# One 4 KB run per partition for the reload of the expert results

## The diff under test

The two results of a token, and its four tiles, lie side by side: row `b*1024 + p*8 + k*4 + t` in place of `k*4096 + b*512 + t*128 + p`. One transfer reloads a batch, 512 KB, eight rows that follow one another for each partition. The batches' landing places are cut anew from the same two buffers, and the destination index advances by 1024 a batch. The scatters' number and row size, the additions and the stores stay.

```diff
-    pairs = (k * NTOK + t * 128 - T).reshape(1, -1) + p[:, None]
+
+    pairs = (k * QT + t - T * TOPK).reshape(1, -1) + QT * TOPK * p[:, None]
...
-        y_in = [[f[:, b * T:(b + 1) * T] for f in (pT_flat, vw_flat)] for b in range(B)]
+        y_in = [f[:, b * T * TOPK:(b + 1) * T * TOPK] for f in (pT_flat, vw_flat) for b in range(B // 2)]
...
-                for k in range(TOPK):
-                    lo = k * NTOK + b * T
-                    sp.dma_start(y_in[b][k].rearrange("p (t d) -> p t d", d=D),
-                                 y_dram[lo:lo + T, :].rearrange("(t p) d -> p t d", p=128)).then_inc(y_ld[b], 16)
+                lo = b * T * TOPK
+                sp.dma_start(y_in[b].rearrange("p (t d) -> p t d", d=D),
+                             y_dram[lo:lo + T * TOPK, :].rearrange("(p t) d -> p t d", p=128)).then_inc(y_ld[b], 16)
...
-                dve.tensor_scalar(d, d, T, None, ALU.add).then_inc(dve_x2n, 1)
+                dve.tensor_scalar(d, d, T * TOPK, None, ALU.add).then_inc(dve_x2n, 1)
...
-                dve.wait_ge(y_ld[b], 16 * TOPK)
+                dve.wait_ge(y_ld[b], 16)
...
-                link(dve.tensor_tensor(xb, xb, y_in[b][0], ALU.add))
-                dve.tensor_tensor(xb, xb, y_in[b][1], ALU.add).then_inc(dve_fin, 1)
+                link(dve.tensor_tensor(xb, xb, y_in[b][:, 0:T], ALU.add))
+                dve.tensor_tensor(xb, xb, y_in[b][:, T:2 * T], ALU.add).then_inc(dve_fin, 1)
```

## What the kernel has to compute

```python
x = x + attn(layernorm(x))                   # x: (8, 512, 128)
xf = layernorm(x).reshape(4096, 128)
topk_w, topk_idx = top_k(softmax(xf @ Wr), 2)
topk_w = topk_w / sum(topk_w)
gate = silu(einsum('th,ehi->tei', xf, Wg))
hidden = gate * einsum('th,ehi->tei', xf, Wu)
x = x + einsum('tei,eih,te->th', hidden, Wd, cw).reshape(8, 512, 128)   # cw: topk_w at topk_idx, else 0
```

## Where the time went without the edit

| what | us |
| --- | --- |
| time before, median of 3 runs (671.19 to 671.84) | 671.47 |
| profiled execution, its own time | 675.48 |
| its span | 673.5 |
| TensorE busy | 615.3 (91%) |
| VectorE busy | 512.2 (76%) |
| the reload's issues (L370), share of the chain | 2% |

### Its profile

How to read it: one execution, slowest core, us unless ns; L and a number is a source line. 1 busy time by engine, 2 the same in 40 slices (tenths; PEclk the granted TensorE clock), 3 DMA queues, 4 the chain that set the end, 5 groups by cost and what they waited for, 6 DMA issues and landing times.

```text
span 673.5 us, 14143 instructions
## 1 busy us (share of the span) xinstructions
PE 615.3 (91%) x4031; PEld 545.0 (81%) x4032; DVE 512.2 (76%) x1703; ACT 392.1 (58%) x1127; POOL 262.3 (39%) x246
## 2 busy tenths in 40 slices
PE   4999999999989999987999999999997999999930
PEld 3788788888878888876888888887897999999930
DVE  5787798888969888894889798899677555565625
ACT  3678567767656776764677568666643444444410
POOL 3764422352162235215312521622546544434420
PEclk9999999999989999998999999999998999999985
DMA  9127000000010000001000000101113222222239
GB/s 279 57 59 171 1 2 1 18 18 1 2 33 1 0 16 17 0 3 32 5 1 5 29 1 1 33 1 33 34 52 100 64 63 62 59 56 67 59 110 288
DMA packets 42163, 30.91 MB, mean 46 GB/s; under 512 B 5008, under 2 KB 39536, under 8 KB 42096
## 3 DMA queue, kind: packets, MB, share of 16 engines
q1 hardware_dynamic: 37456, 20.51, 11.9%
q0 software_dynamic: 4352, 8.99, 3.9%
q10 hardware_dynamic: 288, 0.66, 0.3%
HBM read 17.93 MB, written 12.21 MB: 45 GB/s over the span
## 4 chain that ended last, share of the span: by engine, by line
PE 56%; issue 17%; DVE 9%; POOL 6%; SPq 4%; DMA 3%; ACT 3%; POOLq 0%; DVEq 0%; ACTq 0%
PE bank L507 9%; PE bank L511 9%; PE bank L508 9%; PE bank L771 6%; PE bank L589 6%; PE bank L605 5%; PE bank L610 4%; POOL qT L406 4%; PE bank L760 3%; DVE pr L1068 3%; POOL xs_dram L395 2%; SPq L370 2%; PE bank L745 1%; ACT pr L856 1%; PE bank L570 1%
## 5 line engine op out<-in xcount | busy, mean ns | idle before, releaser
L406 POOL TENSOR_TENSOR qT<-qT_in,qT 128x512 fp32r<-128x512 f32 x64 | 85.1, 1330 | 217.6 <-ACT qT L851 216.0
L856 ACT ACTIVATE pr<-pr,nmax 128x128 f32<-128x128 f32 (+3 forms) x256 | 142.4, 559 | 38.1 <-DVE nmax L1055 36.0
L864 ACT COPY pT<-bank 128x128 f32<-128x128 f32 (+3 forms) x256 | 105.6, 423 | 82.8 <-PE bank L589 80.8
L1055 DVE CUSTOM_DVE_ANT_0 pr<-bank,cst 128x128 f32<-128x128 f32 (+3 forms) x256 | 117.3, 489 | 46.7 <-PE bank L511 41.4
L589 PE MATMUL bank<-cst,pr 128*128 128x128 f32 x640 | 104.0, 275 | 5.8 <-issue 5.5
L1068 DVE TENSOR_SCALAR pr<-pr,rinv 128x128 f32<-128x128 f32 (+3 forms) x256 | 102.1, 443 | 2.3
L482 POOL DMA_INDIRECT y_dram<-pr,wgu_in x72 | 69.5, 965 | 79.8 <-ACT pr L952 76.5
L605 PE MATMUL bank<-pT,vw 128*128 128x384 f32 (+2 forms) x384 | 94.8, 383 | 0.0
L589 PEld LDWEIGHTS bank<-cst,pr 128*128 128x128 f32 x640 | 78.9, 141 | 19.1 <-issue 9.1
L605 PEld LDWEIGHTS bank<-pT,vw 128*128 128x128 f32 x384 | 71.0, 190 | 24.1
L507 PE MATMUL bank<-kT,qT 128*128 128x256 f32 (+2 forms) x192 | 81.1, 422 | 1.5 <-POOL qT L406 1.1
(11 more groups left out here) (152 smaller groups left out, 1227.2 us busy)
## 6 DMA issues: line engine op xcount, KB each, us to landing
wgu_in<-xs_dram SPq DMA_DIRECT2D x72, 65.0 KB, 1.8
x_all<-L_attn_x SPq DMA_DIRECT2D x8, 256.0 KB, 5.3
pT<-y_dram SPq DMA_DIRECT2D x8, 256.0 KB, 5.2
vw<-y_dram SPq DMA_DIRECT2D x8, 256.0 KB, 5.3
out<-x_all SPq DMA_DIRECT2D x8, 256.0 KB, 4.8
wgu_in<-L_ffn_Wg SPq DMA_DIRECT2D x9, 176.0 KB, 2.3
wgu_in<-L_ffn_Wu SPq DMA_DIRECT2D x9, 176.0 KB, 2.5
wd_sb<-L_ffn_Wd SPq DMA_DIRECT2D x2, 576.0 KB, 6.2
```

The lines of the kernel that those rows point to most:

```text
L406: pool.tensor_tensor(qT[1][:, h % 2, :], qT_in[:, h % 2, :], qT[0][:, h % 2, :].bitcast(F32), ALU.subtract).then_inc(pool_ql, 1)
L856: act.activation(p, p, ACT.Exp, bias=nmax[:, h % 2, qt:qt + 1], scale=-1.0, accum_out=rsum[:, h % 2, qt:qt + 1]).then_inc(act_p, 1)
L864: act.copy(pT[:, h % 2, 0:qt + 1, qt * 128:(qt + 1) * 128], t_bank[qt % 2][:, 0:(qt + 1) * 128].rearrange("p (k q) -> p k q", q=128)).then ...
L1055: dve.tensor_tensor_reduce(out=pr[:, h % 2, PR[qt]:PR[qt + 1]], in0=s_bank[qt], in1=cst[:, C_MASK + T - w:C_MASK + T], scale=-SCALE, scala ...
```

## Measured

Faster: a run takes 0.64% less time than it did.

| what | before | after |
| --- | --- | --- |
| median, 20 runs each (us) | 674.81 | 668.48 |
| lowest to highest (us) | 670.11 to 678.0 | 666.45 to 680.76 |
| ratio after to before, 95% interval | | 0.9936 [0.9913, 0.9959] |
| profiled execution, its own time (us) | 675.48 | 673.26 |
| its span (us) | 673.5 | 671.3 |

The kernel became 0.64% faster. The ratio leaves out one disturbed run of the changed kernel, that of 680.76 us. It lies near the quotient of the means, 669.5 / 673.9, and not of the medians: the twenty times before fall into two groups, nine up to 672.24 us and eleven from 674.64 us on, and their median lies at the edge of the upper one. The three runs shown before the change are the first three of these twenty; all three lie in the lower group, with a median of 671.47 us.

What follows compares the result with a forecast made beforehand. The prediction took TensorE to set the pace in the tile loop and transfers to bound the reload at the end. Its sum was 671.5 - 3.5 us, a little more for 4 KB rows: 667.8 us, range 666.0 to 670.2 us.

Steps and rivals of the forecast that it cites:

- the transfers bound this stretch: Reloads at the kernel's end: bound by transfers, not VectorE or issue count; 4.19 MB at 290 GB/s need about 14.5 us.
- the additions follow the loads closely: Kernel's end: sixteen additions of 0.69 us take about 11.5 us behind the first landing, just as long as the loads.
- fewer transfers bring nothing: Reload at the kernel's end: the eight issues saved lie under the transfers and add nothing.
- The rate of 4 KB runs: Reload at the kernel's end: 380 GB/s in all, so 4.19 MB take 11.0 us, 3.5 us less.
- The rival, scatters slowed by rows that lie 4 KB apart: Last scatter's landing doubles from 2.23 us, reload stays at 290 GB/s: 673.7 us; slower was given 0.04.
- the level from which the sum started: Whole kernel before the change: taken as 671.5 us, from which the gain was subtracted.
- a little more: Reload at the kernel's end: an extra gain beyond 3.5 us for the larger share of 4 KB rows, bringing 667.8 us.

## Review

### Why the prediction was right in the mechanism and the gain, and wrong in the level

The main cause: the reload of 4.19 MB was bound by the transfers, and their rate goes with how long a run one packet moves. It rose from 290 GB/s with 512 B runs to 416 to 418 GB/s with 4 KB runs, and the tail of the kernel, from the landing of the last scatter to the end, fell from 23.1 to 19.7 us. With one transfer a batch kept but 512 B runs put back, the tail was 23.4 us and the ratio to the kernel before 0.999 [0.9955, 1.0024]. An estimate from the two rates: one of the sixteen engines spent 28 ns on 512 B and 157 ns on 4 KB. A straight line through both is 10 ns for each packet and 37 ns for each KB, which gives 393 GB/s for runs of 2 KB; 346 to 400 were measured.

- **That the transfers bound this stretch was right.** Leaving out eight of the sixteen additions, 5.5 us of VectorE's time, shortened the tail by 0.1 us only. The chain of waits of the changed kernel does end on additions that stand back to back, yet behind them the stores already stood in the queue at 340 to 346 GB/s. The forecast had the additions follow the loads closely; the last one ended 2.0 us behind the reload (666.03 against about 664.0 us), at no cost.
- **That fewer transfers bring nothing was right.** Eight transfers of 512 B runs gained nothing; sixteen transfers of 2 KB runs had a tail of 20.9 us and a ratio of 0.9951 [0.9912, 0.9989].
- **The rate of 4 KB runs was sized too low, and two losses were not counted; that they cancel is luck.** The forecast took 380 GB/s, from a load of 4 KB and 1 KB rows at the start, and so 3.5 us. At 417 GB/s it would be 4.19 MB / 290 - 4.19 MB / 417 = 14.5 - 10.1 = 4.4 us. The changed kernel fills its queue more slowly against its own rate: in the first 4 us after the first issue it moved 0.97 MB, worth 2.3 us at 417 GB/s, where the kernel before moved 0.79 MB, worth 2.7 us at 290 GB/s, a loss of 0.4 us. And where the reloads give way to the stores, two microseconds ran at 308 GB/s, 0.6 MB, about 0.5 us lost; the kernel before had no dip there. 4.4 - 0.4 - 0.5 = 3.5 us, against 3.4 us measured.
- **The rival, scatters slowed by rows that lie 4 KB apart, did not come about.** With the new reload, the last landing took 2.22 us with neighbouring tokens 4 KB apart and 2.22 us with them 512 B apart, and the tail 19.7 and 19.9 us. The scatters ahead of it paid nothing either: from the first to the last of the 72 it was 159.3 us before the change and 159.1 us after.
- **What failed is the level from which the sum started.** The step was "671.5 - 3.5, a little more": it took the median of three runs, 671.47 us, for the kernel's time. Twenty runs of the same kernel spread from 670.11 to 678.0 us with a median of 674.81 us; the three were among the nine of them up to 672.24 us, and the other eleven began at 674.64 us. These groups go with TensorE's granted clock ahead of the change, as the last section shows. The forecast change, 667.8 / 671.47 = 0.9945, lies inside the measured interval, 0.9936 [0.9913, 0.9959], and the changed kernel's median of 668.48 us lies inside the range of 666.0 to 670.2 us. But the ratio laid on the median of twenty gives 674.81 x 0.9936 = 670.5 us, above that range, and laid on the median of three 667.2 us. A range of 4.2 us for an absolute time was narrower than the spread of the kernel before, 7.9 us.

The Trainium skill, "DMA: Bandwidth & Descriptors", section "Where 436 GB/s comes from", puts the ceiling of the sixteen ports at 435 GB/s, and says that for transfers between HBM and SBUF a limit of about 358 GB/s binds. With 4 KB runs the steady rate was 416 to 418 GB/s in this trace, with one core running: below the first, as the section has it, but above the second, and there the measurement decides. The Trainium skill, on the same page under "Specifications", names 512 B as the smallest transfer for line rate. The trace does not bear this out: at 512 B the reload ran at 290 GB/s and the stores at 346 GB/s, and the measurement decides.

### What to carry to other kernels

Where a stretch is bound by loads in 512 B pieces, let the producer write so that the consumer's partition reads one long run: 512 B, 2 KB and 4 KB runs gave 290, 346 to 400 and 418 GB/s here, and the scattering producer paid nothing for the new order. Merging transfers without lengthening the runs gave nothing. A chain of waits that ends on an engine's back-to-back work does not show that this engine sets the end: look whether a queue behind it is full to the last, and take the gain of a change in a late stage from that stage's own length, not from the spans.

### What the runs showed of the hardware that was not expected

- A load of 512 B runs is slower than a store of 512 B runs on the same queue: 290 against 346 GB/s, in the kernel before and in the kernel with eight transfers of 512 B runs alike.
- The spread of the times goes with TensorE's granted clock, far ahead of the change. Of the twenty runs of the changed kernel, the fourteen up to 670.76 us had a mean granted clock of 0.976 to 0.982, and the six from 671.26 us on one of 0.968 to 0.975. Of nineteen further runs of the kernel before, the eight up to 671.34 us had 0.976 to 0.982, and the eleven from 672.19 us on 0.968 to 0.975 but for one of 0.977. Here are the windows of the changed kernel, then those of the one with the old order of rows, whose instructions ahead of the tail are the same but for the value of a scattered index:

```profile
300.00:400.00 100.00, 92.84 (x573) 79.69 (x572) 80.89 (x288) 62.21 (x177) 37.14 (x33) 0.97 0.04 13
...
520.00:560.00 40.00, 39.13 (x276) 38.26 (x276) 21.87 (x51) 17.10 (x52) 21.02 (x22) 0.92 0.24 68
```

```profile
300.00:400.00 100.00, 95.62 (x598) 81.88 (x597) 83.88 (x301) 64.39 (x185) 38.47 (x34) 1.00 0.04 11
...
520.00:560.00 40.00, 39.34 (x301) 38.39 (x300) 24.00 (x56) 18.20 (x56) 20.11 (x21) 1.00 0.23 65
```

In the first the granted clock was 0.97 and 0.92 of full speed, in the second 1.00 in both, the level of 2.4 GHz throughout, with TensorE 93 to 98% busy in all of them; in the second TensorE issued 25 more matmuls in each stretch, and its last scatter landed 6.4 us earlier (645.18 against 651.62 us). That is nearly twice what the change is worth. From 500 to 520 us it is the other way round, 0.99 in the first and 0.91 in the second. Weighted by their lengths, the three stretches cost the first about 100 x 0.03 + 40 x 0.08 - 20 x 0.08 = 4.6 us more; this is an estimate, and the rest of the 6.4 us was not traced. The order of the rows had little to do with it: 5.1 of the 6.4 us were there at the first scatter to `y_dram` (485.28 against 490.34 us).

Ahead of each fall TensorE had work for only a part of the time. In the changed kernel it was busy for 0.69 us of the 6 us from 302 to 308 us, and from 306 to 310 us the granted clock was 0.50, the level of 1.2 GHz; in the other kernel it was busy for 3.91 us of the same 6 us, and the clock stayed at 1.00. Later both fell: after 2.36 busy us of the 5 us from 515 to 520 us the changed kernel had 0.50 from 520 to 525 us, and after 2.29 of the 5 us from 510 to 515 us the other kernel had 0.66 from 515 to 520 us. Why TensorE had less work at 302 us in one execution than in the other stays open.
